# The second sort of a graph kernel in two parts, beside two layers

## The diff under test

The sort takes a range of columns, and whether to take the maxima. It is called in the first layer for columns 0 to 512, with the maxima, and in the second layer for columns 512 to 1024, without them; each call has 8 turns of 8 halves (before: 8 turns of 16 halves) with the same 6 block rows of products in a turn and one more after the last. The running place of each key (`heap`, in PSUM) is copied to SBUF at the end of a call (`heap_kept`) and starts the second one. The second layer runs `split_parts`, the sort with the products, `back_to_x` and the two stages for the other way of computing a layer, which are skipped when bf16 can hold the counts; the third layer is as it was.

```diff
--- before.py
+++ after.py
@@ -393,7 +393,7 @@
             return dve.tensor_tensor(hot_hi[:, to:to + U, :], iota_bf3[:, :, 0:NB].to_broadcast([P, U, NB]),
                                      stage[:, of:of + U, 3:4].to_broadcast([P, U, NB]), ALU.is_equal)
 
-        def scatter_sorted(q, place, gate, brought_back=False, beside=False):
+        def scatter_sorted(q, place, gate, brought_back=False, beside=None):
 
 
 
@@ -410,14 +410,14 @@
             rank, looked = place([RING]), place([RING])
             skip = place([RING])
             row_u = place([SR], u32)
-            heap = psum[:, 0, 0:NB]
+            heap, heap_kept = psum[:, 0, 0:NB], small[:, 0, :]
             look = [psum[:, 1 + b, 0:U * NB].rearrange("p (u c) -> p u c", c=NB) for b in range(2)]
             key_rows = psum[:, 3:5, :].rearrange("p b c -> p (b c)")
             turned = psum[:, 5, :].bitcast(bf16).rearrange("p (u c) -> p u c", c=P)
-            FOLD = 4 if beside else 1
+            FOLD, from_col, to_col, checking = beside or (1, 0, C, False)
             HALVES = 4 * FOLD
-            TURNS = C // (SR * FOLD)
-            assert C % (SR * FOLD) == 0
+            TURNS = (to_col - from_col) // (SR * FOLD)
+            assert (to_col - from_col) % (SR * FOLD) == 0
 
             BLOCKS = NB // TURNS if beside else 0
             if beside:
@@ -471,7 +471,8 @@
                     i, q = p // PIECES + 1, p % PIECES
                     if q == 0:
                         wait(act, cells_used, K * BLOCKS + (i - 1))
-                        wait(act, checked, (K * BLOCKS + (i - 1)) * SHARES)
+                        if checking:
+                            wait(act, checked, (K * BLOCKS + (i - 1)) * SHARES)
                     act.wait_ge(raw_in[q % 2], (K * (PIECES_T // 2) + (i * (PIECES // 2) + q // 2 + 1)) * 16)
                     spread_piece(act, raw, q % 2, i % 2, q).then_inc(spread_out, 1)
 
@@ -515,9 +516,10 @@
 
                         wait(act, scattered[b], k * (16 * U))
                         half = slice(b * U, b * U + U)
-                        act.copy(stage[:, half, :], cols[:, bass.ds(k * SR + b * U, U), :])
-                        act.copy(stage_bf[:, half, 0:1], cols[:, bass.ds(k * SR + b * U, U), 2:3])
-                        act.mul(stage_bf[:, half, 1:2], cols[:, bass.ds(k * SR + b * U, U), 3:4], float(P)).then_inc(staged, 1)
+                        at = bass.ds(k * SR + (from_col + b * U), U)
+                        act.copy(stage[:, half, :], cols[:, at, :])
+                        act.copy(stage_bf[:, half, 0:1], cols[:, at, 2:3])
+                        act.mul(stage_bf[:, half, 1:2], cols[:, at, 3:4], float(P)).then_inc(staged, 1)
 
                     def program(act):
                         act.wait_ge(heap_set, 1)
@@ -547,12 +549,15 @@
                                 for p in range(pieces_by(HALVES * GAPS - 2), PIECES_T):
                                     spread_next(act, K, p)
                         turns_ahead(act, TURNS, body)
+                        if beside:
+                            act.copy(heap_kept, heap)
                     gated(act, program)
 
                 @block.tensor
                 def _(pe):
                     def program(pe):
-                        pe.matmul(heap, ident[:, :], starts[g][:, :], start=True, stop=True).then_inc(heap_set, 1)
+                        pe.matmul(heap, ident[:, :], heap_kept if from_col else starts[g][:, :], start=True, stop=True).then_inc(
+                            heap_set, 1)
 
                         def products(K):
 
@@ -643,7 +648,7 @@
 
                                     dve.wait_ge(staged, j + 2)
                                     one_hots(dve, hot_lo, hot_hi, stage, ((b + 1) % 2) * U, ((b + 1) % 4) * U).then_inc(hot_made, 1)
-                                for p in shares_of(h):
+                                for p in shares_of(h) if checking else ():
                                     check(dve, K, p)
                                 dve.wait_ge(looked_up, j + 1)
                                 rank_step.done(dve.tensor_tensor(picked, look[b % 2], hot_hi[:, half, :], ALU.mult), dve)
@@ -654,17 +659,18 @@
 
                                 for i in range(products_by(h * GAPS - 1) // NB, products_by(h * GAPS + GAPS - 1) // NB):
                                     add_block(dve, K * BLOCKS + i, 6 + i % 2, cells_used, summed_up)
-                            if beside:
+                            if checking:
                                 dve.wait_ge(checked, (K + 1) * (BLOCKS * SHARES))
                                 rank_step.done(dve.tensor_tensor(largest[:, :], largest[:, :], worst, ALU.max), dve)
-                        turns_ahead(dve, TURNS, body, [rank_step], [3 * HALVES + (1 if beside else 0)])
-                        for p in range(SHARES if beside else 0):
+                        turns_ahead(dve, TURNS, body, [rank_step], [3 * HALVES + (1 if checking else 0)])
+                        for p in range(SHARES if checking else 0):
                             check(dve, TURNS, p)
                         for n in range(BLOCKS * TURNS, NB if beside else 0):
                             add_block(dve, n, 6 + n % 2, cells_used, summed_up)
-                        if beside:
+                        if checking:
                             dve.wait_ge(checked, NB * SHARES)
                             rank_step.done(dve.tensor_tensor(largest[:, :], largest[:, :], worst, ALU.max), dve)
+                        if beside:
                             dve.wait_ge(summed_up, NB)
                     gated(dve, program)
 
@@ -1550,18 +1556,21 @@
                         pool.wait_ge(fetched_rows, 32 * CC)
                     when(pool, BY_ROWS, program)
 
+        SORT_PARTS = ((2, 0, C2 // 2), (2, C2 // 2, C2))
         for layer in range(3):
             load_layer(layer)
             project(f"_l{layer}", conv_out if layer else normed, D, scaled, weights=W_sb)
-            if layer == 0:
+            if layer < 2:
                 split_parts()
-                scatter_sorted(second, rank_place(), None, beside=True)
-                choose_way()
+                fold, from_col, to_col = SORT_PARTS[layer]
+                scatter_sorted(second, rank_place(), None, beside=(fold, from_col, to_col, layer == 0))
+                if layer == 0:
+                    choose_way()
                 back_to_x()
                 prepare_rows()
-                add_neighbours(0)
+                add_neighbours(layer)
             else:
-                add_neighbours(layer)
+                add_neighbours(2)
                 add_by_bf16_matrix()
 
 
```

## The computation

```python
def gcn_layer(x, W, b, src, dst, num_nodes):
    deg = jax.ops.segment_sum(ones, dst, num_segments=num_nodes)
    dinv = jnp.where(deg > 0, jax.lax.rsqrt(deg), 0.0)
    h = x @ W
    msg = h[src] * (dinv[src] * dinv[dst])[:, None]
    return jax.ops.segment_sum(msg, dst, num_segments=num_nodes) + b
...
x = x + gcn(gcn(gcn(layernorm(x))))
...
e = leaky_relu(a_src[src] + a_dst[dst])          # 131072 edges + loops
alpha = softmax of e over the edges of one dst
agg = segment_sum(h[src] * alpha[:, :, None], dst)
scores = layernorm(agg + b_gat).mean over heads  # gates: the best 2 of 4 experts
out = sum over experts of gate * (gelu(x @ W1 + b1) @ W2 + b2)
```

## The kernel as it stood

| what | value |
|---|---|
| time, median of 3 runs (lowest to highest) | 7094.26 us (7089.66 to 7097.77) |
| the profiled execution's own time | 7093.36 us |
| its span in the profile | 7091.5 us |
| PE busy | 4942.9 us (70%) |
| PE weight loads busy | 3950.0 us (56%) |
| VectorE busy | 2821.7 us (40%) |
| ScalarE busy | 2223.3 us (31%) |
| GpSimd busy | 2205.6 us (31%) |
| first and last scatter of the sort start at | 1714.8 and 3039.2 us |

### Its profile

How to read it: one execution, slowest core, us unless ns; L and a number is a source line. 1 busy time by engine, 2 the same in 40 slices (tenths; PEclk the granted TensorE clock), 3 DMA queues, 4 the chain that set the end, 5 groups by cost and what they waited for, 6 DMA issues and landing times. The chain is left out here.

```text
span 7091.5 us, 112232 instructions
## 1 busy us (share of the span) xinstructions
PE 4942.9 (70%) x39621; PEld 3950.0 (56%) x39622; DVE 2821.7 (40%) x6916; ACT 2223.3 (31%) x3203; POOL 2205.6 (31%) x2226
## 2 busy tenths in 40 slices
PE   7357777576999999959999799994499995000000
PEld 5334444355888888848888688883466663000000
DVE  8766666585888888830000200002200000001545
ACT  1146555415443434343333433331222221000000
POOL 0100000002777777710000000000277777775220
PEclk9975555558999999979999899997599997555555
DMA  0123333402222222213333233333422221110016
GB/s 14 22 99 165 164 165 165 167 19 76 64 62 60 62 60 60 59 62 100 100 100 101 74 100 100 100 100 105 124 44 50 45 45 29 8 8 15 25 62 218
DMA packets 301645, 566.48 MB, mean 80 GB/s; under 512 B 81248, under 2 KB 214440, under 8 KB 293945
## 3 DMA queue, kind: packets, MB, share of 16 engines
q1 hardware_dynamic: 230330, 548.07, 23.7%
q0 software_dynamic: 71040, 14.79, 3.0%
HBM read 317.38 MB, written 245.65 MB: 79 GB/s over the span
## 5 line engine op out<-in xcount | busy, mean ns | idle before, releaser
L1262 PE MATMUL psum<-arena 128*128 128x256 bf16 x21609 | 2502.7, 274 | 97.1 <-DVE arena L1396 82.0
L1262 PEld LDWEIGHTS psum<-arena 128*128 128x128 bf16 x21609 | 2070.7, 98 | 338.7 <-issue 70.6
L1732 POOL DMA_INDIRECT arena<-table,arena x1024 | 1020.5, 997 | 2377.6 <-DVEq L147 2050.2
L684 POOL DMA_INDIRECT sorted<-arena x1024 | 1013.5, 990 | 1668.9 <-POOLq L682 1357.0
L1278 ACT COPY arena<-arena 128x1568 bf16<-128x1568 bf16 x588 | 871.6, 1498 | 1015.8 <-PE psum L1262 694.8
L981 ACT CAST arena<-psum 128x1568 f32 x392 | 574.7, 1466 | 427.5 <-PE psum L967 427.5
L1269 DVE TENSOR_TENSOR arena<-arena,psum 128x256 f32 (+1 forms) x147 | 61.8, 420 | 1522.5 <-PE psum L1262 1522.5
L1842 DVE TENSOR_TENSOR_SCAN arena<-arena 128x1024 f32<-128x1024 f32 x32 | 70.8, 2283 | 1449.5 <-PEq L150 1448.7
L960 PE MATMUL psum<-arena 128*128 128x196 bf16 x3136 | 618.1, 354 | 0.7 <-DVE arena L934 0.7
L1866 PE MATMUL psum<-ident,arena 128*4 128x128 f32 (+1 forms) x6 | 2.3, 375 | 845.6 <-DVE arena L1849 499.8
L1866 PEld LDWEIGHTS psum<-ident,arena 128*4 128x4 f32 (+1 forms) x6 | 0.5, 82 | 846.5 <-DVE arena L1849 500.2
(11 more groups left out here) (279 smaller groups left out, 5028.6 us busy)
## 6 DMA issues: line engine op xcount, KB each, us to landing
arena<-adjacency SPq DMA_DIRECT2D x588, 392.0 KB, 3.2
adjacency<-arena SPq DMA_DIRECT2D x49, 3136.0 KB, 8.9
y_dram<-arena SPq DMA_DIRECT2D x196, 128.0 KB, 1.7
arena<-y_dram SPq DMA_DIRECT2D x28, 896.0 KB, 11.2
table<-arena SPq DMA_DIRECT2D x21, 896.0 KB
sorted<-arena POOLq DMA_INDIRECT x1024
arena<-table,arena POOLq DMA_INDIRECT x1024
arena<-in_x_dram SPq DMA_DIRECT2D x2, 6144.0 KB
```

Of the source, the lines that this page charges most:

```text
L684: pool.indirect_dma_start(out=rows[:, :], out_offset=bass.IndirectOffsetOnAxis(ap=row_u[:, r:r + 1], axis=0), in_=stage[:, r, :], in_offse ...
L1262: last = pe.matmul(to, cells_bf[:, s_ * NB + c, :], part[:, c, :], start=c == 0 and i == 0, stop=c == NB - 1 and i == 2)
L1732: pool.indirect_dma_start(out=edge[:, r, :], out_offset=None, in_=table2[:, :], in_offset=bass.IndirectOffsetOnAxis(ap=idx2_all[:, r:r + 1 ...
```

## Measured

Faster: a run takes 0.62% less time than it did.

| | before | after |
|---|---|---|
| time, median (lowest to highest) | 7095.18 us (7089.66 to 7097.77, 4 runs) | 7050.4 us (7048.77 to 7052.55, 4 runs) |
| ratio, 95% interval | | 0.9938 [0.9921, 0.9955] |
| span of the profiled execution | 7091.5 us | 7047.8 us |

What follows compares the result with a forecast made beforehand. The prediction took GpSimd's scatters to bound the old sort stage and PE both stages after the change. 7094 us less 66 of PE waiting plus 22 of added work gave 7050 us, range 6990 to 7098.

Steps and rivals of the forecast that it cites:

- the forecast's account of the gain: In the two layers' stages: of 106 us in which PE waited, 40 us stay idle, so 66 us are gained.
- The main cause: In the old first layer's stage: GpSimd sets the pace, one scatter about every 1.29 us, 1024 of them filling 1326 us.
- the 512 scatters which leave the first stage: Moved to the second layer: their 660 us of GpSimd time are not what can be won, only PE's 106 us of waiting.
- PE's idle time: In the sort's stages: longer gaps hide ScalarE's copies better, cutting 106 us idle to some 40 over two layers.
- the right wait: In the sort's stage before: PE stands 66.2 us before the histogram products, mostly for ScalarE's copies.
- The added work: Around and in the second layer: newly exposed serial work, set against the plain stage's 40 us beyond PE time, adds 22 us net.
- the splitting of the features into three bf16 parts: Ahead of the second layer's products: formerly hidden under the first ones, it now stands alone, over 30 us.
- the sort's start, the copy back and two barriers: Around the second layer's sort: serial additions, some 32 us of the sum, within the net 22 us.
- The forecast's rival: In both layers: the sort's waits stay as long per half, PE keeps 106 us idle, about 7116 us; slower had 0.16.

## Review

### Why the prediction came out as it did

The time is 7050.4 us, and 7050 had been forecast, with 6990 to 7098 as its range; but the forecast's account of the gain was wrong in one step, and two gains that it didn't have made up for it. That the number is met within 1 us is luck.

The main cause, forecast and shown: in the kernel before, GpSimd sent one scatter every 1.29 us, 1024 of them in one stage, and the rest of that stage was held to this pace. With half of the scatters left out of the kernel before, and nothing else changed, it took 7016.9 instead of 7096.1 us. Taking 335 us of work from VectorE, the next suspect at 86% busy, changed nothing (7095.1 us, ratio 0.9997 [0.9988, 1.0007]). In the changed kernel, halving the scatters once more brings nothing (7052.7 against 7050.4 us): with 512 in each layer, GpSimd waits for ranks and PE sets the pace. With that the change gained 89 us in the two stages with the sort and behind the first (295.6 - 221.3 + 14.4); 43 of them went to work that now stands alone (35.6 us ahead of the second stage, 7.1 behind it), and 46 are left.

The forecast also held that the 512 scatters which leave the first stage, some 660 us of GpSimd's time, are not what is won, as PE has the same products to do. That was right: the two stages last 1047 us each instead of 1343 and 827.

The step that failed is PE's idle time. The forecast had 106 us of it in the first stage of before, trusted longer gaps to hide ScalarE's copies, and expected "some 40 us of idle time to be left over the two layers: 66 us gained". PE is idle for 51 us in the first stage and 52 in the second. Without the second sort's start (12.0 us from the first fetch to the first product, which belongs to what was added), 91.5 us are left where 106.8 were: 15 us gained, not 66. The forecast had the right wait in view: the histogram products' 66.2 us in 1000 are down to nothing. With half of the scatters left out of the kernel before, 30.9 us of it stayed, so about half was the pace of the scatters; that the longer gaps took the rest is argued from the changed kernel, where nothing is left. But a wait that was 0.1 us in 1000 before has come in its place: PE stands 23.7 us in 900 until ScalarE has spread the next piece of the matrix, beside 14.6 us of its own issue, and there are two such stages now. ScalarE is not too slow for this: it is busy for 361 of the 900 us. In one such wait ScalarE had stood 5.45 us for PE's matmuls of the sort, then made the sort's copies, and only then spread the piece that PE wanted: the spreading stands behind these copies in its program. No run moved the spreading ahead of the copies, so what that would win is open.

Two gains were not in the forecast. PE's busy time over the two stages fell from 1236.0 + 790.5 = 2026.5 to 996.1 + 995.5 = 1991.6 us, 35 us less for the same products. The clock is a small part of this: of PE's busy time in these two stages, 43 us before and 38 us after fell in spells in which it was granted at its lower level, half of the higher one (1.2 and 2.4 GHz), where work takes twice as long; so the clock is worth some 3 us. The end of a matmul is modelled, so busy time can hold waiting, and PE's pauses fell from 134 in 1000 us of the first stage to 20 in 900; that the other 32 us went with them is argued, not shown. The kernel before with half of the scatters left out points the same way: it has 103 pauses in 1000 us, and 1214.4 us of busy time instead of 1236.0 for the same 13349 matmuls. Of these 22 us the clock makes up 9, by 37 and 19 us of busy time at the lower level. The second gain: behind the first stage the kernel before waited 15 us for the last scatters after PE and VectorE were through; now that wait is 1 us, and the stretch 14.4 us shorter. Together 15 + 35 + 14 = 64 us, where 66 were forecast for another reason.

The added work was sized well: 22 us net were forecast. Measured, the splitting of the features into three bf16 parts, which now stands alone, costs 35.6 us, the copy back with the two skipped stages 7.1, the second sort's start 12.0, against the 36.0 us by which the plain layer's stage exceeded its PE time: 18.7 us net. Some 32 us of the forecast's sum, for the sort's start, the copy back and two barriers, came from no row; 19.1 were measured for these, and the splitting cost more than the 30 us given to it.

The forecast's rival, in which PE keeps its 106 us of idle time and only the added work is left (7116 us), was nearer on the idle time, with 91.5 us measured, than the forecast's 40. The 66 us by which it missed the time are for the most part these 15 us and the two gains that it didn't have either, the 35 us of busy time and the 14 us behind the stage.

The Trainium skill, in Perfetto Trace Analysis, section Identifying the Most-Contended Engine, says to find the bottleneck by occupancy, and that for GpSimd occupancy is also a fair measure of how close it is to roofline. This case's trace does not agree: in 1000 us of the old stage GpSimd was 76% busy, VectorE 86% and PE 92%, and the one at 76% set the pace, since each 0.99 us scatter was followed by 0.30 us of issue. The measurement decides. The same section says that PE's busy share is no good measure of how close PE is to roofline; the 35 us of busy time that vanished while the products stayed fit that.

### What to carry to other kernels

Here an engine whose instructions followed one another with nothing but "issue" between them was at its limit at 76% busy: add the issue gaps to the busy time before ranking the engines of a stage, and then test the first by taking work from it. Spreading such an engine's work over two stages was worth the waiting behind it, not the moved work itself: 79 us were to be had by taking scatters away, and of the 89 us that the change gained it kept 46, because preparation that had been hidden under the first products came out into the open. When a stage is made denser, look for the next wait in line, and at its order as well as its load: here it became the spreading of the matrix by ScalarE, which was 40% busy and had the spreading behind copies that wait for PE.

### What the runs showed of the hardware

PE's busy time in the profile is not a constant of the matmuls issued: the same 13349 took 1236.0 us of it when paced by GpSimd and 1214.4 us when not. The clock alone does not make the difference: in stretches of 100 us with the clock granted in full, PE did 10.99 matmuls in a us of busy time in the first case and 11.13 in the second. And VectorE's load did not touch GpSimd's scatters: their mean was 988 ns beside a VectorE that was 86% busy, and 989 ns beside one that was 61% busy.
